# Moving layer 0's normalisation of probabilities and three layer norms from VectorE to GpSimd, and two casts into ScalarE's copies

### Which function is being tuned?

```python
def _layernorm(x, axis=-1, eps=1e-05):
    m = jnp.mean(x, axis=axis, keepdims=True)
    v = jnp.var(x, axis=axis, keepdims=True)
    return (x - m) / jnp.sqrt(v + eps)
...
        attn = jax.nn.softmax(scores, axis=-1)
        out = jnp.einsum('bhqk,bhkd->bhqd', attn, v_h)
...
        def act_quant(x):
            scale = 127.0 / jnp.clip(jnp.max(jnp.abs(x), axis=-1, keepdims=True), 1e-05)
            q = jnp.clip(jnp.round(x * scale), -128.0, 127.0) / scale
            return x + jax.lax.stop_gradient(q - x)
...
        h = bitlinear(x, w1, b1)
        h = jax.nn.gelu(h, approximate=False)
        return bitlinear(h, w2, b2)
...
    x = x + _L0_xattn_ref(_layernorm(x, axis=-1), ctx_1024, ctx_1024, mask_BxS2_bk0, L0_xattn_Wq, L0_xattn_bq, L0_xattn_Wk, L0_xattn_bk, L0_xattn_Wv, L0_xattn_bv, L0_xattn_Wo, L0_xattn_bo)
    x = x + _L0_ffn_ref(_layernorm(x, axis=-1), L0_ffn_w1, L0_ffn_b1, L0_ffn_w2, L0_ffn_b2)
    x = x + _L1_xattn_ref(_layernorm(x, axis=-1), ctx_1024, ctx_1024, mask_1x1xSxS2_ik0, L1_xattn_Wq, L1_xattn_bq, L1_xattn_Wk, L1_xattn_bk, L1_xattn_Wv, L1_xattn_bv, L1_xattn_Wo, L1_xattn_bo)
    x = x + _L1_ffn_ref(_layernorm(x, axis=-1), L1_ffn_W_fc, L1_ffn_b_fc, L1_ffn_A_fc, L1_ffn_B_fc, L1_ffn_W_proj, L1_ffn_b_proj, L1_ffn_A_proj, L1_ffn_B_proj)
```

### Which lines change?

GpSimd now multiplies layer 0's exponentials by the reciprocals (VectorE still forms the sums and reciprocals), and forms the normalised input of layer norms 1, 2 and 3 in two passes over 128x256, a subtraction ahead of the power and a product behind it. VectorE's subtraction of the rounding constant with its cast is gone: TensorE transposes the f32 values, constant included, and ScalarE subtracts the constant in the copy that it made before. The tiles qbf are gone. All four ORDER strings are new (one line of them is shown).

```diff
@@ -32,6 +32,7 @@
 RMS_EPS = 1e-5
 QMAX = 127.0
 ROUND = 12582912.0
+POOL_NORMS = (1, 2, 3)
 MASKED = -1e30
 SCALE_L0 = 0.125
 SCALE_L1 = float(1.0 / np.sqrt(np.float32(8)))
@@ ORDER @@
 ORDER = {
-    "pool": ("0032321P1P0P010001P111302303032210220110300000000102010011132211111120311122223122231203222223230303"
+    "pool": ("2103P0310P00P12100100111133223023032302102200130000010P001000021111112111312203311122221222322210323"
...
@@ -87,15 +88,15 @@
            ("xT6", 1), ("exp3", 2), ("probsT3", 2), ("valuesT3", 1), ("headsT3", 1), ("xT7", 1), ("r_exp", 2), ("silu", UNITS)]
 ACT_SIDE = [("unitsT", 4), ("yw", 2 * E3)]
 POOL_SIDE = [("sum", E3)]
-DVE_OUT = [("var0", 2), ("xh0", 2), ("shift0", 2), ("norm0", 2), ("var1", 2), ("xh1", 2), ("quant1", 1), ("hid", 2),
-           ("var_h", 2), ("quant2", 1), ("x1", 2),
-           ("var2", 2), ("xh2", 2), ("shift1", 2), ("heads1", 2), ("var3", 2), ("xh3", 2), ("var4", 2), ("xh4", 2),
+DVE_OUT = [("var0", 2), ("xh0", 2), ("shift0", 2), ("rc0", 2), ("var1", 2), ("quant1", 2), ("hid", 2),
+           ("var_h", 2), ("quant2", 2), ("x1", 2),
+           ("var2", 2), ("shift1", 2), ("heads1", 2), ("var3", 2), ("var4", 2), ("xh4", 2),
            ("sx_neg", 1), ("x2", 2),
            ("var5", 2), ("xh5", 2), ("wv", 1), ("unit_max", 4), ("mix", 2), ("x3", 1),
            ("var6", 2), ("xh6", 2), ("q3", 1), ("shift3", 2), ("heads3", 2), ("x4", 1), ("var7", 2), ("xh7", 2), ("r_neg", 1),
            ("h", UNITS)]
 DVE_SIDE = [("wte", 1)]
-POOL_OUT = [("rs0", 2), ("xb0", 1), ("rs1", 2), ("rms1", 4), ("xb1", 1), ("rms2", 4), ("rs2", 2), ("xb2", 1), ("rs3", 2),
+POOL_OUT = [("rs0", 2), ("xb0", 1), ("norm0", 2), ("rs1", 3), ("xh1", 1), ("rms1", 4), ("xb1", 1), ("rms2", 4), ("rs2", 3), ("xh2", 1), ("xb2", 1), ("rs3", 3), ("xh3", 1),
             ("xb3", 1), ("rs4", 2), ("rs5", 2), ("vmix", 16), ("rs6", 2), ("rs7", 2)]
 
 
@@ -147,6 +148,7 @@
         wpj = sb("wpj", [P, FF // P, D])
         wmean = sb("wmean", [P, 2])
         mhalf = sb("mhalf", [P, TILES])
+        unround = sb("unround", [P, 1])
 
         MV = sb("MV", [P, 2, B, NC8 * P])
         M0, VO0 = (MV[:, k, :, :].rearrange("p b (c k) -> p b c k", c=NC8) for k in range(2))
@@ -173,7 +175,7 @@
                 self.prod = prod[:, 1280 * k:1280 * k + 1280]
                 if k == 0:
                     self.E1 = sb("E1", [P, TILES, NC8 * P])
-                    self.qbf, self.qTbf = (sb(name, [P, TILES, FF], BF16) for name in ("qbf", "qTbf"))
+                    self.qTbf = sb("qTbf", [P, TILES, FF], BF16)
                 else:
                     flat = self.EF[:, :, :, :].rearrange("p t h q -> p (t h q)")
                     self.E1 = flat[:, 0:2048].rearrange("p (t k) -> p t k", t=TILES)
@@ -396,13 +398,14 @@
             pool.dma_start(m0w, mask0).then_inc(ld_m0, 16)
             pool.memset(KVbd[:, NC8 // 2:NC8, :, :], 0.0).then_inc(memsets, 1)
             pool.memset(mhalf[:, :], -0.5).then_inc(memsets, 1)
+            pool.memset(unround[:, :], -ROUND).then_inc(memsets, 1)
             pool.memset(ones_bf[:, :], 1.0).then_inc(memsets, 1)
             pool.memset(prod[:, 2048:2560], 0.0).then_inc(memsets, 1)
             pool.dma_start(m1i[:, :, :], mask1.rearrange("(t p) k -> p t k", p=P)).then_inc(ld_masks, 16)
             pool.dma_start(m2i[:, :, :], mask2).then_inc(ld_masks, 16)
             for v in Vbd[1:]:
                 pool.memset(v[:, :, :, :], 0.0).then_inc(memsets, 1)
-            pool.wait_ge(memsets, 6)
+            pool.wait_ge(memsets, 7)
 
             def tiny(n, part, op, after=True):
 
@@ -415,7 +418,13 @@
                 yield
                 pool.wait_ge(*dve_out.at(n, f"var{l}"))
                 tiny(n, f"rs{l}", lambda: pool.tensor_scalar(w.ve[:, :], w.mv[:, :, 1], EPS, None, ALU.add), after=False)
+                if l in POOL_NORMS:
+                    tiny(n, f"rs{l}", lambda: pool.tensor_tensor(
+                        w.XH[:, :, :], w.X, w.mv[:, :, 0:1].to_broadcast([P, TILES, D]), ALU.subtract), after=False)
                 tiny(n, f"rs{l}", lambda: pool.tensor_tensor(w.rs[:, :], w.ve[:, :], mhalf[:, :], ALU.pow))
+                if l in POOL_NORMS:
+                    tiny(n, f"xh{l}", lambda: pool.tensor_tensor(
+                        w.XH[:, :, :], w.XH[:, :, :], w.rs[:, :].unsqueeze(2).to_broadcast([P, TILES, D]), ALU.mult))
 
             def add_bias(n, k, name):
                 w = batches[n]
@@ -443,6 +452,12 @@
                 yield from rstd(n, 0)
                 pool.wait_ge(ld_x, 16)
                 add_bias(n, 0, "bo0")
+                for s in range(TILES):
+                    yield
+                    pool.wait_ge(*dve_out.at(n, "rc0", s + 1))
+                    e = w.slot.E1[:, s, :].rearrange("p (m k) -> p m k", k=CTX)
+                    pool.tensor_tensor(e, e, w.rc[:, s, :].unsqueeze(2).to_broadcast([P, 16, CTX]),
+                                       ALU.mult).then_inc(*pool_out.mark(n, "norm0"))
                 yield from rstd(n, 1)
                 tiny(n, "rms1", lambda: pool.tensor_tensor(w.ve[:, :], w.rs[:, :], w.rs[:, :], ALU.mult))
                 tiny(n, "rms1", lambda: pool.tensor_tensor(w.ve[:, :], w.ve[:, :], w.mv[:, :, 1], ALU.mult))
@@ -592,13 +607,13 @@
                 yield from probs_transposed(n, 0, E1)
                 yield
                 act.wait_ge(*pe_out.at(n, "quantT1"))
-                copy(qTbf[:, :, 0:P], w.both.bitcast(BF16)[:, :, 0:P]).then_inc(*act_out.mark(n, "quantT1"))
+                act.activation(qTbf[:, :, 0:P], w.both[:, :, 0:P], ACT.Identity, bias=unround[:, 0:1]).then_inc(*act_out.mark(n, "quantT1"))
                 yield
                 act.wait_ge(*dve_out.at(n, "hid"))
                 act.activation(E1[:, :, 512:1024], E1[:, :, 0:512], ACT.Gelu).then_inc(*act_out.mark(n, "gelu1"))
                 yield
                 act.wait_ge(*pe_out.at(n, "quantT2"))
-                copy(qTbf[:, :, :], w.both.bitcast(BF16)[:, :, 0:FF]).then_inc(*act_out.mark(n, "quantT2"))
+                act.activation(qTbf[:, :, :], w.both, ACT.Identity, bias=unround[:, 0:1]).then_inc(*act_out.mark(n, "quantT2"))
 
             def s2(n):
                 w = batches[n]
@@ -921,6 +936,8 @@
                 w = batches[n]
                 stats(n, f"var{l}", w.X)
                 yield
+                if l in POOL_NORMS:
+                    return
                 dve.wait_ge(*pool_out.at(n, f"rs{l}"))
                 for s in range(TILES):
                     dve.tensor_scalar(w.XH[:, s, :], w.X[:, s, :], w.mv[:, s, 0:1], w.rs[:, s:s + 1],
@@ -994,10 +1011,8 @@
                 c.step(dve.scalar_tensor_tensor(s1, ra, QMAX, w.rsm[:, :], ALU.mult, ALU.mult))
                 c.settle()
                 for s in range(TILES):
-                    c.step(dve.tensor_scalar(E1[:, s, 0:width], src[:, s, :], s1[:, s:s + 1], ROUND, ALU.mult, ALU.add))
-                c.settle()
-                dve.tensor_scalar(w.slot.qbf[:, :, 0:width], E1[:, :, 0:width], ROUND, None,
-                                  ALU.subtract).then_inc(*dve_out.mark(n, mark))
+                    dve.tensor_scalar(E1[:, s, 0:width], src[:, s, :], s1[:, s:s + 1], ROUND, ALU.mult,
+                                      ALU.add).then_inc(*dve_out.mark(n, mark))
                 return deq
 
             def s1(n):
@@ -1013,10 +1028,7 @@
                     e = E1[:, s, :].rearrange("p (m k) -> p m k", k=CTX)
                     c.step(dve.tensor_reduce(w.sm[:, s, :], e, X_AXIS, ALU.add))
                     c.settle()
-                    c.step(dve.reciprocal(w.rc[:, s, :], w.sm[:, s, :]))
-                    c.settle()
-                    dve.tensor_tensor(e, e, w.rc[:, s, :].unsqueeze(2).to_broadcast([P, 16, CTX]),
-                                      ALU.mult).then_inc(*dve_out.mark(n, "norm0"))
+                    dve.reciprocal(w.rc[:, s, :], w.sm[:, s, :]).then_inc(*dve_out.mark(n, "rc0"))
                 yield
                 dve.wait_ge(*pool_out.at(n, "xb0"))
                 dve.wait_ge(*pe_out.at(n, "attn0"))
@@ -1024,7 +1036,7 @@
                 c.settle()
 
                 yield from layer_norm(n, 1)
-                dve.wait_ge(*dve_out.at(n, "xh1"))
+                dve.wait_ge(*pool_out.at(n, "xh1"))
                 dve.wait_ge(ternary_ready, 2)
                 deq = yield from rms_quant(n, "rms1", "quant1", w.XH[:, :, :], D, 0)
                 for s in range(TILES):
@@ -1322,7 +1334,7 @@
                     for b in (2 * n, 2 * n + 1):
                         job_read(max(m for m in range(len(JOBS)) if JOBS[m][3] == b))
                 for s in range(TILES):
-                    pe.wait_ge(*dve_out.at(n, f"xh{l}", s + 1))
+                    pe.wait_ge(*(pool_out.at(n, f"xh{l}") if l in POOL_NORMS else dve_out.at(n, f"xh{l}", s + 1)))
                     mm = pe.transpose(w.banks[s][:, 0:P], w.XH[:, s, :], ident)
                 mm.then_inc(*pe_out.mark(n, f"xT{l}"))
 
@@ -1372,13 +1384,13 @@
 
```

(31 more changed lines are left out.)

### What did one profiled run look like?

How to read it: one execution, slowest core, us unless ns; L and a number is a source line. 1 busy time by engine, 2 the same in 40 slices (tenths; PEclk the granted TensorE clock), 3 DMA queues, 4 the chain that set the end, 5 groups by cost and what they waited for, 6 DMA issues and landing times.

```text
span 495.4 us, 7581 instructions
## 1 busy us (share of the span) xinstructions
PE 427.7 (86%) x2708; PEld 321.8 (65%) x2708; DVE 353.1 (71%) x857; ACT 259.0 (52%) x554; POOL 173.0 (35%) x231
## 2 busy tenths in 40 slices
PE   5998885778765898997699778999899999999997
PEld 4586673226644665675475555677768888888885
DVE  4896888999898768847948876887778557344231
ACT  3226241145366358685645725788736448445443
POOL 5500214102433338879045505625710210121211
PEclk9979977689998599999769968999999999999999
DMA  8700000180000000000000000000000000000000
GB/s 301 262 1 1 0 2 1 59 292 0 1 1 1 0 1 0 2 1 2 0 0 1 1 1 1 2 1 1 1 0 1 2 1 11 1 2 11 1 11 12
DMA packets 7828, 12.29 MB, mean 25 GB/s; under 512 B 640, under 2 KB 6208, under 8 KB 7664
## 3 DMA queue, kind: packets, MB, share of 16 engines
q1 hardware_dynamic: 7696, 11.75, 7.1%
q0 software_dynamic: 96, 0.07, 0.1%
HBM read 11.29 MB, written 0.52 MB: 24 GB/s over the span
## 4 chain that ended last, share of the span: by engine, by line
PE 62%; DVE 24%; ACT 7%; issue 5%; DMA 1%; POOL 1%; POOLq 0%; DVEq 0%
PE ps L1583 16%; PE ps L1596 8%; DVE prod L1133 3%; PE ps L1509 3%; PE ps L1538 3%; PE ps L1522 2%; DVE mx L938 2%; PE ps L1339 2%; DVE prod L1138 2%; PE ps L1237 2%; PE ps L1258 2%; PE ps L1617 2%; PE ps L1503 2%; PE ps L1472 2%; PE ps L1400 1%
## 5 line engine op out<-in xcount | busy, mean ns | idle before, releaser
L1583 PE MATMUL ps<-XT,gu_sb 128*128 128x256 f32 (+1 forms) x384 | 93.9, 385 | 0.6 <-DVE MV L1206 0.5
L1206 DVE TENSOR_TENSOR MV<-MV,ps 128x256 f32<-128x256 f32 (+1 forms) x96 | 37.4, 415 | 55.8 <-ACT MV L706 55.7
L1583 PEld LDWEIGHTS ps<-XT,gu_sb 128*128 128x128 f32 (+1 forms) x384 | 65.0, 181 | 16.8 <-DVE MV L1206 3.6
L521 ACT ACTIVATE MV<-ps 128x1024 f32<-128x1024 f32 (+3 forms) x50 | 35.1, 714 | 39.2 <-PE ps L1553 8.2
L706 ACT ACTIVATE MV<-ps 128x256 f32<-128x256 f32 (+1 forms) x96 | 34.1, 382 | 39.0 <-PE ps L1583 37.0
L417 POOL TENSOR_SCALAR ve<-mv 128x2 f32<-128x2 f32 x32 | 7.1, 222 | 133.1 <-DVE mv L918 133.0
L1596 PE MATMUL ps<-dn_sb,MV 128*128 128x128 f32 (+1 forms) x384 | 49.0, 277 | 2.9 <-DVE MV L1206 2.9
L1596 PEld LDWEIGHTS ps<-dn_sb,MV 128*128 128x128 f32 (+1 forms) x384 | 46.6, 191 | 7.2 <-DVE MV L1206 5.0
L484 POOL TENSOR_TENSOR prod<-XG,wv 128x1280 f32<-128x1280 f32 x16 | 38.1, 2378 | 19.9 <-DVE wv L1106 18.7
L521 ACT ACTIVATE EF<-ps 128x1024 f32<-128x1024 f32 (+2 forms) x24 | 23.3, 970 | 27.7 <-PE ps L1408 8.9
L514 POOL TENSOR_TENSOR xall<-xall,XH 128x256 f32<-128x256 f32 x16 | 11.5, 725 | 68.1 <-ACT XH L698 68.0
(11 more groups left out here) (269 smaller groups left out, 960.4 us busy)
## 6 DMA issues: line engine op xcount, KB each, us to landing
gu_sb<-in_gateup SPq DMA_DIRECT2D x1, 2816.0 KB, 10.4
gu_sb<-in_wa SPq DMA_DIRECT2D x3, 512.0 KB, 8.2
dn_sb<-in_down SPq DMA_DIRECT2D x2, 512.0 KB, 12.4
we_sb<-in_we SPq DMA_DIRECT2D x1, 716.0 KB, 12.4
gu_sb<-in_wa SPq DMA_DIRECT2D x1, 640.0 KB, 4.5
wc_sb<-in_wc SPq DMA_DIRECT2D x1, 640.0 KB, 10.6
rows_sb<-in_rows SPq DMA_DIRECT2D x1, 576.0 KB, 7.5
xall<-in_x SPq DMA_DIRECT2D x1, 512.0 KB, 6.5
```

Of the source, the lines that this page charges most:

```text
L521: return act.activation(out_ap, in_ap, ACT.Copy)
L1206: dve.tensor_tensor(w.HT[u % 6][0:m, :], w.SG[u % 2][0:m, :], slot_bank(n, "up", u)[0:m, 256:512], ALU.mult).then_inc(*dve_out.mark(n, "h"))
L1583: mm = pe.matmul(slot_bank(n, "up", u)[0:m, 256 * k:256 * k + 256], gu_sb[:, k, e * I3 + i0:e * I3 + i0 + m], batches[n].XT[:, :, :].rearr ...
```

### What were the times without the change?

| | before |
|---|---|
| median of three runs | 494.16 us |
| the profiled execution | 497.42 us |
| its span | 495.4 us |
| TensorE (PE) busy | 427.7 us (86%) |
| TensorE weight loads (PEld) | 321.8 us (65%) |
| VectorE (DVE) busy | 353.1 us (71%) |
| ScalarE (ACT) busy | 259.0 us (52%) |
| GpSimd (POOL) busy | 173.0 us (35%) |
| granted clock of TensorE, mean | 0.927 |
| chain of waits | PE 62%, DVE 24%, ACT 7%, issue 5% |

### Did it help?

Slower: a run takes 1.9% more time than it did.

The changed kernel is slower: 503.85 us (median of four runs, 502.75 to 506.14) against 494.12 us, a ratio of 1.0187 with a 95% interval of 1.0128 to 1.0246, where 487 us was predicted.

The account below looks back on a forecast made before the run. The prediction took VectorE to bound the first third and TensorE the last 165 us. A gain of 8 us early and 2 us from 150 to 330 us, less 3 us, gave -7 us: 487 us, range 479 to 496.

Parts of the forecast that it names:

- VectorE sets the pace in the first third: From 37 to 150 us VectorE is busy for 97.7 of 113 us, TensorE for 87.0, GpSimd for 24.3.
- some 23 us of its work go: VectorE loses divisions (9.8 us), twelve layer-norm pairs (9.4 us) and casts; about 16 us of this before 150 us.
- 8 us had been forecast from this work: Half of the early VectorE gain, 8 us, should be kept with four batches woven together.
- a division on GpSimd takes 2 us: Each of eight 128x1024 products on GpSimd was estimated at 2 us, 16 us in all.
- a pass of a norm 0.73 us: GpSimd's 24 layer-norm passes were put at 0.73 us each, 17.5 us in all.
- 2 us had been estimated: TensorE transposing f32 instead of bf16, eight in 1.07 us against 0.62 us, costs 2 us more in all.
- has room for 33 us: GpSimd can take the moved divisions and layer-norm passes, 33 us of work.
- a division there comes only 0.8 us later: Each division's result comes about 0.8 us later from GpSimd than from VectorE.
- The strongest way to the other side: Norms queued behind 2.37 us products on in-order GpSimd hold TensorE up: 500 us; slower by over 1% had chance 0.10.
- 8 + 2 - 3 = 7 us: Whole kernel: 8 us early gain, 2 us from 150 to 330 us, less 3 for later hand-overs and TensorE's extra work.
- only 2 us had been counted: Between 150 and 330 us the change was to gain 2 us more.
- the last 165 us are TensorE's and only shift: From 330 us to the end TensorE is busy for 158.2 of 165.4 us, so this part only starts earlier.

### Why was the prediction wrong?

Main cause: two all-partition reductions on GpSimd, each with a pause of 5.7 to 6.0 us ahead of it and 7.2 to 7.3 us behind it, had lain in GpSimd's idle time (with both replaced by copies, the kernel before took 0.9986 of its time, interval 0.9942 to 1.0029); the change put a division of layer 0's probabilities, which TensorE waits for, directly behind each. TensorE waited 8.5 and 12.6 us for these two divisions. Moving both reductions together behind batch 0's divisions, with nothing else changed, took the changed kernel from 1.0187 to 0.9692 of the kernel before, 24.5 us. So the measured +9 us is made of about -15 us by the rest of the change and +24.5 us by the pauses.

- That VectorE sets the pace in the first third, and that some 23 us of its work go: the work went as said, and its worth was near the forecast. The instructions that went add up to 22.6 us by their groups (10.0 us divisions, 8.2 us layer-norm pairs, 4.4 us casts). VectorE's busy time fell by 18.6 us; where the other 4 us came in stays open. With the pauses off the path, the last batch's layer 0 began its last sum 6.1 us earlier than in the kernel before, where 8 us had been forecast from this work.
- That a division on GpSimd takes 2 us and a pass of a norm 0.73 us: right and a little high; they took 1.90 us and 0.61 to 0.63 us. TensorE's eight f32 transpositions of quantised values took 1.04 us where the granted clock was 1.00 (95.9 to 97.0 us), near the 1.07 us expected; with the reductions together all forty took 6.8 us against 4.2 us in bf16, 2.6 us more where 2 us had been estimated.
- **That GpSimd, busy for 24.3 us of the 113 us from 37 to 150 us, "has room for 33 us", and that a division there comes only 0.8 us later: this is the step that failed.** Idle was read as free, and the pauses were put at nothing without a reason. The trace of the kernel before showed, in the same stretch, 6.0 us of idle time ahead of the second reduction and 7.6 us behind it, both with the releaser "issue", that is, with no data awaited. In no run here did GpSimd execute anything within such a pause, and whatever stood next in its queue began behind it. Of the two divisions that stood behind a reduction, one ran 13.4 us after it could have (47.7 against 34.3 us) and one 10.9 us after its reciprocals were there (83.0 against 72.1 us).
- The strongest way to the other side was named as norms held up behind a 2.37 us product, with a time of 500 us. That time is near the measured 503.85 us by luck: with the reductions replaced by copies and the same order, products included, the changed kernel took 0.9712 of the kernel before, 2.9% less, so queueing behind products did not make it slow.
- The gain, put at 8 + 2 - 3 = 7 us, was too small. With the reductions together and the rest of the change in place, the kernel came out 0.9692 of the kernel before, 15.2 us faster. Batch 0's layer 0 ended no earlier there (80.3 against 80.6 us), so none of it came from the first batch; the last batch's layer 0 began its last sum 6.1 us earlier (163.7 against 169.8) and the last feed-forward 14.2 us earlier (299.9 against 314.1). So 8.1 us came between these two points, where only 2 us had been counted. What made them was not isolated. One term that the sum didn't have is TensorE's own speed: in that run the granted clock from 150 to 330 us was 0.94 against 0.89, and TensorE was busy for 418.8 us in all against 427.7 us. Part of this is a difference between executions: the kernel before with its reductions left out, the same speed within its interval, had 422.0 us in its profile.
- That the last 165 us are TensorE's and only shift: right. From 330 us on TensorE is busy for 163.0 of 165 us in the changed kernel, at a granted clock of 1.00.

### What carries over to other kernels?

Before work is moved to an engine that looks idle, list its idle pieces and what ended each: a piece that ended with no release (here "issue", 5.7 to 7.6 us on both sides of a 0.4 us reduction) is not room but a pause that the next instruction inherits. Such a pause can also hide in a wait for data: ahead of the first reduction of the kernel before stand 5.9 us that the profile puts down to VectorE. When an in-order queue gets work from the critical path, look at each item that will stand ahead of it, also those that cost nothing until now. Rare instructions of that kind belong next to each other and in front of a real wait; here moving both reductions together, behind batch 0's divisions and ahead of a wait of 12.2 us, turned +1.9% into -3.1%.

### What did the runs show of the hardware?

- The pause comes with the switch between ordinary instructions and reductions, not with each reduction. Two reductions in a row had one pause ahead of the first (5.69 and 5.72 us in the two runs in which they stood together) and none between them (0.41 us, then 0.44 us). With copies in their place the pauses were gone.
- The way back is the longer one: 7.1 to 7.6 us in every run where an ordinary instruction stood ready, against 5.6 to 6.0 us on the way in.
- TensorE's two long waits were followed by matmuls at a lower clock. The granted clock of the changed kernel was 0.53 from 73 to 85 us, in which TensorE was idle for 12 us, so nearly all the time the lower of its two levels (1.2 of 2.4 GHz), and 0.78 from 85 to 98 us. The eight transpositions of batch 0's second tile, behind the wait of 8.5 us, took 1.94 us; with the reductions together, where no wait stood ahead of them, 1.04 us. A long wait is not needed for the slow ones: batch 1's first eight took 1.94 us behind the wait of 12.6 us, and as much behind one of 1.8 us in the run with the reductions together.
- With the same instructions TensorE's busy time was 427.3 us in the changed kernel and 418.8 us with the reductions together. So of the 24.8 us between the two profiled spans, 8.5 us are slower matmuls and 16.3 us idle time. Not all of the 8.5 us is due to the pauses: 2.1 us lie between 27.7 and 34.1 us, ahead of the first pause (busy for 6.4 against 4.3 us, granted clock 0.63 against 0.84).

The changed kernel behind its second long wait (the columns are the stretch, its length, PE, PEld, DVE, ACT and POOL busy, TensorE's clock and the DMA), and the transpositions of the run with the reductions together:

```profile
73.00:85.00 12.00, 0.00 (x1) 0.03 (x1) 2.93 (x9) 1.13 (x2) 2.41 (x3) 0.53 0.00 1
85.00:98.00 13.00, 12.30 (x76) 11.32 (x76) 7.31 (x28) 3.40 (x4) 5.18 (x10) 0.78 0.01 2
```
```profile
40.43 1.04 PE L1351 MATMUL ps<-const_sb,E 128*128 128x128 f32 x8
...
63.97 1.94 PE L1351 MATMUL ps<-const_sb,EF 128*128 128x128 f32 x8 [1.81 <-POOL EF L459]
```
